# Two half-row products and cut masks for the attention scores of an eight-core transformer block

## The edit

Full scores are two products, a coarse one of 48 rows and a fine one of 50 rows (48 and the two rows of the shift), each at partitions 0 to 63 for even heads and 64 to 127 for odd heads. Coarse and fine rows lie in two planes of the same tile. The masks are split into the upper and the lower 64 contraction rows, for which identity and masks are stored twice, the second time rolled by 64 rows; the part whose mask is zero in half its columns runs over the other half alone. The constant rows of zeros are no longer needed. The diff, with what only counts semaphores left out:

```diff
@@ -87,12 +87,13 @@
+    both = (lambda x: np.stack([x, np.roll(x, P // 2, axis=0)], axis=1))
-        "c_identb": ident.astype(bf), "c_mask_s": mask_s, "c_mask_t": mask_t, "c_heads": heads,
+        "c_identb": both(ident.astype(bf)), "c_mask_s": both(mask_s), "c_mask_t": both(mask_t), "c_heads": heads,
...
@@ -110,14 +111,9 @@
-def parity(x, odd):
-
-    return x[:, odd * GH // 2:(odd + 1) * GH // 2]
-
-
-def place_of(head):
-
-    return head % 2 * GH // 2 + head // 2
+def plane(x, fine):
+
+    return x[:, fine * GH // 2:(fine + 1) * GH // 2]
...
@@ -145,8 +141,7 @@
-        self.identb = sb("identb", [P, P], BF16)
-        self.mask_s, self.mask_t = sb("mask_s", [P, P], BF16), sb("mask_t", [P, P], BF16)
+        self.identb, self.mask_s, self.mask_t = (sb(name, [P, 2, P], BF16) for name in ("identb", "mask_s", "mask_t"))
...
@@ -170,15 +165,14 @@
-                rows = parity(dst[row:row + 3 * D], odd).rearrange("q b t -> q (b t)")
+                rows = plane(dst[row:row + 3 * D], fine).rearrange("q b t -> q (b t)")
-    def constant_rows(self, pool, gpsimd, q, k, before):
-
-        for n, (dst, value) in enumerate(((parity(k[SHIFT[0]], 0), 1.0), (parity(q[0:D], 1), 0.0),
-                                          (parity(k[0:D], 1), 0.0), (parity(k[SHIFT[1]], 1), 1.0))):
-            gpsimd.memset(dst, value).then_inc(self.s_ones, 1)
-            pool.wait_ge(self.s_ones, before + n + 1)
+    def constant_rows(self, pool, gpsimd, k, before):
+
+        for odd in range(2):
+            gpsimd.memset(plane(k[SHIFT[odd]], 1), 1.0).then_inc(self.s_ones, 1)
+            pool.wait_ge(self.s_ones, before + odd + 1)
...
@@ -622,13 +616,13 @@
-STACKED = ((0, 0, 0), (1, 64, 0), (0, 3 * D, 1), (1, D, 1))
+STACKED = ((0, 0, 0), (1, 64, 0), (0, 2, 1), (1, 66, 1))
-SHIFT = (slice(6 * D, 6 * D + 2), slice(0, 2))
-WIDE = SHIFT[0].stop
-FULL = (slice(0, 6 * D + 2), slice(0, 64 + 3 * D))
+FINE = (slice(0, 2 + 3 * D), slice(64, 66 + 3 * D))
+SHIFT = (slice(0, 2), slice(64, 66))
+WIDE = SHIFT[1].stop
...
@@ -659,21 +653,31 @@
     return [bank[:, odd, 0:each * width].rearrange("p (a s) -> p a s", a=each) for odd in range(2)]
 
 
+def triangle(nc, banks, identb, mask, spans):
+
+
+    each = banks[0].shape[1]
+    for part, span in enumerate(spans):
+        for odd in range(2):
+            rows, kept = slice(odd * P // 2, (odd + 1) * P // 2), int(odd != part)
+            moving = mask[rows, kept, span].rearrange("p (o t) -> p o t", o=1)
+            mm = nc.tensor.matmul(banks[odd][:, :, span], identb[rows, kept], moving.broadcast_to([P // 2, each, moving.shape[2]]),
+                                  start=False, stop=part == 1, skip_group_check=True)
+    return mm
+
+
 def row_units(nc, bank, u, q, k, mask_s, identb):
 
     i, heads, c0, c1 = RU[u]
     banks = row_banks(bank, len(heads), c1 - c0)
     diagonal = c1 == (i + 1) * P
-    for x in range(len(heads) // 2):
+    for x, first in enumerate(heads[::2]):
         for odd in range(2):
-            c, head = COARSE[odd], place_of(heads[2 * x + odd])
-            mm = nc.tensor.matmul(banks[odd][:, x], q[c, head, i * P:(i + 1) * P], k[c, head, c0:c1], start=(x == 0),
+            mm = nc.tensor.matmul(banks[odd][:, x], plane(q, 0)[COARSE[odd], first // 2, i * P:(i + 1) * P],
+                                  plane(k, 0)[COARSE[odd], first // 2, c0:c1], start=(x == 0),
                                   stop=not diagonal and x == len(heads) // 2 - 1, skip_group_check=True)
     if diagonal:
-        mask = mask_s[:].rearrange("p (o s) -> p o s", o=1).broadcast_to([P, len(heads) // 2, P])
-        for odd in range(2):
-            mm = nc.tensor.matmul(banks[odd][:, :, i * P - c0:c1 - c0], identb[:], mask, start=False, stop=True,
-                                  skip_group_check=True)
+        mm = triangle(nc, [b[:, :, i * P - c0:c1 - c0] for b in banks], identb, mask_s, (slice(0, P), slice(P // 2, P)))
     return mm
...
@@ -1093,18 +1097,16 @@
                 t0 = max(j * P - h * HALF, 0)
                 diag, width, each = j >= 4 * h, HALF - t0, len(heads) // 2
                 banks = [score[k % RING][:, x, 0:each * width].rearrange("p (a t) -> p a t", a=each) for x in range(2)]
-                for y in range(each):
-                    for x in range(2):
-                        head = heads[each * x + y]
-                        c, place_ = FULL[head % 2], place_of(head)
-                        mm = nc.tensor.matmul(banks[x][:, y], kst[n % SLOTS][c, place_, j * P:(j + 1) * P],
-                                              qst[n % SLOTS][c, place_, h * HALF + t0:(h + 1) * HALF], start=(y == 0),
-                                              stop=not diag and y == each - 1, skip_group_check=True)
+                q, key = qst[n % SLOTS], kst[n % SLOTS]
+                for y, first in enumerate(heads[::2]):
+                    for fine, rows_of in enumerate((COARSE, FINE)):
+                        for odd in range(2):
+                            mm = nc.tensor.matmul(banks[odd][:, y], plane(key, fine)[rows_of[odd], first // 2, j * P:(j + 1) * P],
+                                                  plane(q, fine)[rows_of[odd], first // 2, h * HALF + t0:(h + 1) * HALF],
+                                                  start=(y == 0 and not fine), stop=fine == 1 and not diag and y == each - 1,
+                                                  skip_group_check=True)
                 if diag:
-                    mask = mask_t[:].rearrange("p (o t) -> p o t", o=1).broadcast_to([P, each, P])
-                    for x in range(2):
-                        mm = nc.tensor.matmul(banks[x][:, :, 0:P], identb[:], mask, start=False, stop=True,
-                                              skip_group_check=True)
+                    mm = triangle(nc, [b[:, :, 0:P] for b in banks], identb, mask_t, (slice(0, P // 2), slice(0, P)))
                 mm.then_inc(s_unit, 1)
 
             def values(n, v):
...
@@ -1174,7 +1176,7 @@
-                nc.vector.tensor_copy(parity(qst[n % SLOTS][SHIFT[0]], 0)[:, :, half(h)],
+                nc.vector.tensor_copy(plane(qst[n % SLOTS][SHIFT[0]], 1)[:, :, half(h)],
...
@@ -1239,7 +1241,7 @@
-                nc.scalar.copy(parity(qst[n % SLOTS][SHIFT[1]], 1)[:, :, half(h)],
+                nc.scalar.copy(plane(qst[n % SLOTS][SHIFT[1]], 1)[:, :, half(h)],
...
@@ -1308,7 +1310,7 @@
-                    tile_of(n, v)[:, heads[0]:heads[-1] + 1, t0:HALF].rearrange("p (b a) t -> p b a t", a=each),
+                    tile_of(n, v)[:, heads[0]:heads[-1] + 1, t0:HALF].rearrange("p (a b) t -> p b a t", b=2),
...
@@ -1374,7 +1376,7 @@
-                hi, lo = (shp[:, c, :, SHIFT[0].start + s::-SHIFT[0].start] for s in range(2))
+                hi, lo = (shp[:, c, :, s::SHIFT[1].start] for s in range(2))
...
@@ -1396,9 +1398,9 @@
-                pool.wait_ge(s_ones, 10 + n)
+                pool.wait_ge(s_ones, 6 + n)
-                early.constant_rows(pool, nc.gpsimd, qst[i], kst[i], 3 + 4 * i)
+                early.constant_rows(pool, nc.gpsimd, kst[i], 3 + 2 * i)
```

More of the change, by code:

```diff
@@ L488, in _ @@
                 elif n == 0:
-                    early.constant_rows(pool, nc.gpsimd, early.q0, early.k0, 0)
+                    early.constant_rows(pool, nc.gpsimd, early.k0, 0)
                 else:
                     pool.wait_ge(s_tp, NT)
-                    early.constant_rows(pool, nc.gpsimd, early.q1, early.k1, 4)
+                    early.constant_rows(pool, nc.gpsimd, early.k1, 2)
             nc.gpsimd.memset(early.shp[:], 0.0).then_inc(early.s_ones, 1)
-            pool.wait_ge(early.s_ones, 9)
+            pool.wait_ge(early.s_ones, 5)
         @block.tensor
@@ L1048, in denominators @@
                 if (n, h) == (0, 0):
-                    pe.wait_ge(s_ones, 11)
+                    pe.wait_ge(s_ones, 7)
                 for v in terms:
@@ L1068, in shifts @@
                         c = x * HALF + i * P
-                        mm = nc.tensor.transpose(miscb[0:WIDE, c:c + P], shp[:, h * TB // 2 + i, x], identb[:])
+                        mm = nc.tensor.transpose(miscb[0:WIDE, c:c + P], shp[:, h * TB // 2 + i, x], identb[:, 0])
                 mm.then_inc(s_misc, 1)
@@ L1131, in _ @@
                         pe.wait_ge(s_vg[x // 2 % 2], 16 * (x // 4 + 1))
-                        pe.wait_ge(s_ones, 3 + 4 * SLOTS if x > 1 else 8)
+                        pe.wait_ge(s_ones, 3 + 2 * SLOTS if x > 1 else 4)
                         pe.wait_ge(s_sheven, 2 * x + 1)
```

## What the kernel has to compute

```python
s = jnp.einsum('bthd,bshd->bhts', q, k) * scale
s = jnp.where(mask, s, NEG)          # mask: lower triangle, T x T
a = jax.nn.softmax(s, axis=-1)
o1 = jnp.einsum('bhts,bshd->bthd', a, v1)
o2 = jnp.einsum('bhts,bshd->bthd', a, v2)
...
attn_freq = f1 - lambda_full * f2    # f1, f2: rfft of the two sets' outputs
...
out = attn @ Wout
```

## The kernel as it stood

| | |
|---|---|
| time, median of 3 runs | 584.21 us (583.38 to 584.72) |
| span of the profiled execution, slowest core | 581.1 us (576.0 to 581.1 over the cores) |
| TensorE busy | 510.8 us, 88% |
| VectorE busy | 429.5 us, 74% |
| GpSimd busy | 361.8 us, 62% |
| ScalarE busy | 301.4 us, 52% |
| full scores (L1100), 384 matmuls | 88.1 us busy |
| coarse scores (L670), 336 matmuls | 49.4 us busy |
| masks of the full scores (L1106), 192 matmuls | 29.9 us busy |
| masks of the coarse scores (L675), 168 matmuls | 27.0 us busy |

### Its profile

How to read it: one execution, slowest core, us unless ns; L and a number is a source line. 1 busy time by engine, 2 the same in 40 slices (tenths; PEclk the granted TensorE clock), 3 DMA queues, 4 the chain that set the end, 5 groups by cost and what they waited for, 6 DMA issues and landing times. The chain is left out here.

```text
span 581.1 us, 9284 instructions; the slowest of 8 cores (576.0 to 581.1 us)
## 1 busy us (share of the span) xinstructions
PE 510.8 (88%) x3504; PEld 287.8 (50%) x3504; DVE 429.5 (74%) x631; ACT 301.4 (52%) x460; POOL 361.8 (62%) x253
## 2 busy tenths in 40 slices
PE   2699899698989999799999899998785899999875
PEld 1587676333423544224444245443444677866653
DVE  5776396588989777858778986756169899988545
ACT  2263221575776768477766668588563323332211
POOL 2240359679899999998489671977140145666620
PEclk9999899999999999989999999999997999999878
DMA  7916913620700714200906700000030920100000
GB/s 191 294 56 230 232 45 127 144 39 1 182 2 2 200 37 104 78 0 15 223 1 150 251 1 2 1 1 1 28 81 22 257 85 19 37 2 1 0 1 36
DMA packets 30162, 46.18 MB, mean 79 GB/s; under 512 B 5443, under 2 KB 17347, under 8 KB 30118
## 3 DMA queue, kind: packets, MB, share of 16 engines
q1 hardware_dynamic: 28822, 43.36, 27.5%
q10 hardware_dynamic: 1296, 2.23, 1.1%
HBM read 33.51 MB, written 12.06 MB: 78 GB/s over the span
## 5 line engine op out<-in xcount | busy, mean ns | idle before, releaser
L688 DVE TENSOR_REDUCE nm<-score 128x2 f32<-128x1024 f32 (+3 forms) x140 | 151.7, 1112 | 37.1 <-PE score L670 21.1
L1310 ACT ACTIVATE plain<-score 128x1024 f32<-128x1024 f32 (+1 forms) x112 | 97.5, 901 | 34.9 <-PE score L1100 18.6
L1364 POOL TENSOR_TENSOR base<-base,plain 128x2048 f32<-128x2048 f32 x22 | 99.6, 4527 | 13.5 <-PE acc L1120 9.1
L1100 PE MATMUL score<-q,k 98*128 98x512 bf16 (+7 forms) x384 | 88.1, 330 | 5.8 <-DVE nm L688 2.3
L1162 DVE TENSOR_TENSOR base<-base,plain 128x1536 f32<-128x1536 f32 (+1 forms) x30 | 62.4, 2080 | 9.5 <-PE acc L1120 4.2
L1310 ACT ACTIVATE base<-score 128x1024 f32<-128x1024 f32 x48 | 48.7, 1027 | 19.8 <-PE score L1106 14.1
L670 PE MATMUL score<-k,q 48*128 48x512 bf16 (+3 forms) x336 | 49.4, 334 | 6.0 <-DVE nm L688 2.7
L1120 PE MATMUL acc<-plain,vg 128*32 128x512 f32 (+3 forms) x576 | 50.8, 464 | 1.2 <-ACT plain L1310 1.1
L1100 PEld LDWEIGHTS score<-q,k 112*128 112x128 bf16 (+1 forms) x384 | 28.3, 98 | 43.3 <-DVE nm L688 17.2
L670 PEld LDWEIGHTS score<-k,q 48*128 48x128 bf16 x336 | 13.6, 93 | 48.9 <-issue 21.2
L1466 POOL TENSOR_TENSOR m_rstd<-m_rstd,m_half 128x1 f32<-128x1 f32 x10 | 6.4, 636 | 49.0 <-DVE m_rstd L1462 49.0
(11 more groups left out here) (302 smaller groups left out, 1183.9 us busy)
## 6 DMA issues: line engine op xcount, KB each, us to landing
q<-piece_scratch SPq DMA_DIRECT2D x32, 192.0 KB, 4.7
k<-piece_scratch SPq DMA_DIRECT2D x32, 192.0 KB, 5.9
piece_scratch<-n_pieces SPq DMA_DIRECT2D x12, 256.0 KB, 3.8
piece_scratch<-raws SPq DMA_DIRECT2D x6, 512.0 KB, 4.3
raws<-in_W_in SPq DMA_DIRECT2D x4, 768.0 KB, 11.0
q<-in_query SPq DMA_DIRECT2D x8, 256.0 KB, 5.0
v_scratch<-ys ACTq DMA_DIRECT2D x8, 256.0 KB, 3.9
vg<-v_scratch SPq DMA_DIRECT2D x4, 512.0 KB, 6.6
```

Source lines behind the costliest of these rows:

```text
L688: return vec.tensor_reduce(out, src, AX.X, ALU.max, negate=True)
L1100: mm = nc.tensor.matmul(banks[x][:, y], kst[n % SLOTS][c, place_, j * P:(j + 1) * P], qst[n % SLOTS][c, place_, h * HALF + t0:(h + 1) * HA ...
L1310: nc.scalar.activation(tile_of(n, v)[:, heads[0]:heads[-1] + 1, t0:HALF].rearrange("p (b a) t -> p b a t", a=each), score[k % RING][:, :, ...
L1364: nc.gpsimd.tensor_tensor(total, total, tile_of(n, v)[:, :, t0:HALF], ALU.add)\
```

## Timing with the edit

The edit hardly moved the run time (-0.46%).

The changed kernel takes 581.08 us (580.24 to 582.14, 6 runs), the kernel before beside it 583.78 us (583.15 to 584.72, 6 runs): a ratio of 0.9954, with a 95% interval of 0.9942 to 0.9965. It is faster by 2.7 us, or 0.46%, where 10.7 us were forecast.

The account below looks back on a forecast made before the run. Attention was taken to be bound mainly by TensorE, GpSimd and VectorE close behind in places. Fewer switches and smaller masks save some 17 us, about 10 kept, giving 573.5 us, range 565 to 583.

Parts of the forecast that it names:

- The mechanism on TensorE: In attention, score products in different array halves run side by side (0.32 us, not 0.43); each change of form costs 0.11.
- strongest objection: 744 more matmuls can't issue fast enough: 0.05 us on 384 half-row pairs gives back 19 us, about 586; slower 0.08.
- The saving: TensorE in attention: 1.0 us from switches, 0.2 to 0.3 from masks, together 1.2 per 21.6 us, some 17 over 320.
- nine passages fewer in 21.6 us: Attention, 299.76 to 321.40 us: 24 switches of array form before, 15 after, 9 x 0.11 = 1.0 us saved.
- the discount: Where GpSimd and VectorE are at 90% and more, the static order waits for them; about 10 of 17 us kept.

## Review

### Why the change brought 2.7 us where 10.7 were forecast

Attention is here the stretch from the start of the first exponential to the start of the last, averaged over the eight cores of a profile; the span of a die is the median of its four cores'.

**The mechanism on TensorE was read rightly.** The forecast said that products in different halves of the array run side by side, and that each passage between half-row, full-row and 32-column products costs 0.11 us. The records of attention give a median of 0.22 us from a full-row product of 512 columns to the next full-row one and 0.31 to a half-row one, so a passage costs 0.09 us. The forecast's strongest objection, that the added half-row products can't be issued fast enough, did not come true: eight of 128 columns took 0.23 us, four full-row ones 0.22. With the masks alone put back to full rows, 263 more passages and a few us of mask columns added 26.4 us of TensorE time and made the kernel 1.4% slower than it had been before the change. The Trainium skill, TensorEngine Tiling (Array Packing), section Tiling Modes, says that changing the tiling mode, and not just the tile, drains the engine. By that rule each change of form has a price and a change of half none; the trace agrees, with 0.09 us for the one, and 0.003 to 0.005 us from start to start for two products in different halves.

**The saving was put too high, by the count and the price.** The forecast took nine passages fewer in 21.6 us for the whole 320 us, which makes 133; the records of attention have 110 fewer (331 to 221). At 0.09 instead of 0.11 us they are worth 10 us, not 14 to 15. TensorE's busy time in attention fell by 9 to 10 us (280.9 to 271.9 in the profile of the measured comparison, and 271.2 when the changed kernel was run once more), and by 12 us where the other engines had been relieved of most of their additions, against the 17 of the forecast.

**The step that failed is the discount: "I keep about 10 us".** The forecast saw that GpSimd and VectorE were busy for over 90% of some stretches, and still let more than half of the saving through. Of 9 us, attention kept 0.5 (0.8 of 9.7 when the changed kernel was run once more). That is the main cause of the outcome: GpSimd's and VectorE's work held attention almost as tightly as TensorE's did. It was shown by cutting the additions of exponentials on both of those engines to an eighth of their columns, in the old and in the changed kernel. Attention then took 288.1 and 281.3 us, 6.8 us apart, where it is 297.9 and 297.3 uncut. With GpSimd's additions cut alone it was 294.4 and 289.3, 5.1 us apart. These additions therefore account for some 6 us of what attention lost. They are not all of it: with both cut TensorE had 12 us less to do and attention was 6.8 us shorter. On one core TensorE then idled 5.1 us more than in the old kernel with the same cuts, and 2.7 of these were waits for exponentials that had not yet freed a score buffer; no run took that link away.

How a saving is lost can be read on one core of each kernel whose first exponential starts at the same time to 0.01 us (107.32 and 107.31). Timeline of the kernel before, two of GpSimd's additions, the exponential behind them, and TensorE:

```profile
129.88 9.15 POOL L1364 TENSOR_TENSOR base<-base,plain 128x2048 f32<-128x2048 f32 x2
...
134.81 0.39 PE L670 MATMUL score<-k,q 48*128 48x512 bf16 x2
...
137.36 1.28 PE L1120 MATMUL acc<-plain,vg 128*32 128x384 f32 x16
...
139.15 0.60 ACT L1310 ACTIVATE plain<-score 128x512 f32<-128x512 f32 x1 [2.01 <-POOL base L1364]
...
139.79 0.43 PE L1120 MATMUL acc<-plain,vg 128*32 128x128 f32 x8 [1.15 <-ACT plain L1310]
```

And of the changed kernel, from an execution in which no core fell to a clock of 0.81:

```profile
129.93 9.13 POOL L1366 TENSOR_TENSOR base<-base,plain 128x2048 f32<-128x2048 f32 x2
...
134.39 0.39 PE L676 MATMUL score<-k,q 48*128 48x512 bf16 x2
...
136.67 1.28 PE L1122 MATMUL acc<-plain,vg 128*32 128x384 f32 x16
...
139.17 0.60 ACT L1312 ACTIVATE plain<-score 128x512 f32<-128x512 f32 x1 [2.63 <-POOL base L1366]
139.82 0.43 PE L1122 MATMUL acc<-plain,vg 128*32 128x128 f32 x8 [1.87 <-ACT plain L1312]
```

At 134 us the changed kernel's TensorE is 0.42 us ahead, and 0.69 us at the value products at 136.67 (137.36 before). Then the exponential waits for the tile that GpSimd still adds from, TensorE waits for the exponential, and both kernels go on at the same time, 139.8 us. The brackets hold the whole gain: 1.87 us of waiting instead of 1.15. A wait of 1.15 us in the profile before, ended by GpSimd's work, was the sign that what TensorE saved ahead of it would be lost there.

The releaser of a wait is only the next link: TensorE's wait stands under ScalarE (`ACT plain`), and ScalarE's own line leads on to GpSimd. The same chain explains why TensorE's waits before the change looked harmless: 17 us in 298. They were short, but spread over the stage, and at them another engine sets the time.

**A spell of low clock took a little more back.** Busy times of the same core from 134 us on (length; PE, PEld, DVE, ACT, POOL; granted clock, DMA share, GB/s), before and then changed:

```profile
134.00:141.00 7.00, 5.55 (x65) 2.39 (x54) 5.44 (x5) 1.71 (x3) 6.92 (x3) 1.00 0.00 0
141.00:145.00 4.00, 3.61 (x36) 1.21 (x33) 4.00 (x5) 2.12 (x4) 2.23 (x3) 1.00 0.87 180
```

```profile
134.00:141.00 7.00, 4.73 (x84) 2.47 (x78) 5.92 (x4) 1.70 (x3) 6.92 (x3) 1.00 0.00 0
141.00:145.00 4.00, 4.00 (x30) 0.77 (x26) 4.00 (x5) 1.42 (x2) 2.22 (x3) 0.57 0.83 205
```

GpSimd's 6.92 us are the same. TensorE did 4.73 us of work where it had done 5.55, and then its granted clock fell to the 1.2 GHz level for 3.4 us. This happened on 7 of 8 cores in one profile of the changed kernel and on 5 of 8 in the other, on none before and on none with the cut additions. The four other cores had as little to do and kept the clock; one of them:

```profile
135.42:142.42 7.00, 4.73 (x76) 2.15 (x70) 5.66 (x4) 2.26 (x3) 6.92 (x3) 1.00 0.00 0
142.42:146.42 4.00, 3.32 (x48) 1.18 (x43) 3.87 (x4) 1.50 (x2) 3.25 (x3) 1.00 0.54 138
```

So the shorter work alone does not decide it, and what does is open. Its price can be read: from the 19th exponential to the 45th these four cores took 49.3 to 49.4 us and the twelve others 50.0 to 50.3, so 0.7 to 1.0 us, and nothing of it came back later in attention. By these figures attention would, as an estimate, have kept 1.2 to 1.3 us without it instead of 0.5 and 0.8, which leaves the main cause as it is.

**What was gained lies mostly ahead of attention.** From the first row product to the first exponential, cores took 45.0 us before and 43.1 us in the execution of the changed kernel at full clock, 1.9 us less where attention was 0.8 us shorter (44.1 in the profile of the measured comparison, part of it at 0.81). This stretch holds row products with masks between projections, and no additions of exponentials. Whether that is why the gain comes through here was not tried by a run.

**The clock ahead of attention took part of that.** In the profile of the measured comparison all cores of the changed kernel ran at 0.81 for 27 to 34 us between 35 and 79 us, and the time from the first projection to the first exponential was 89.0 us, as in the kernel before (89.1), against 86.4 in another profile of the changed kernel at full clock: 2.6 us. When the changed kernel was run once more, and that stretch stayed at 1.00 in the profile, it was 5.9 us faster than the one before, not 2.7. All six timed runs of the measured comparison had a mean granted clock of 0.952 to 0.966 on their cores, against 0.964 to 0.973 in the profile without the 0.81; that the clock explains the rest of the difference is likely, but where in the run it was lower is recorded for one of the six only. The Trainium skill, TensorE: Matmul & The Clock Gate, section Seeing it yourself, tells of a limiter of 13/16 (0.8125) on a die when three or more of its cores run dense matmuls, held while the load lasts. The level agrees. But all eight cores of the kernel before ran the same projections without it, so here the measurement decides: it comes in some executions and not in others.

**What stays open.** Part of both differences lies not in the average core but in the slowest, which sets the time. In the six runs of the measured comparison the average core of the changed kernel took 577.2 to 578.0 us and its slowest 1.1 to 2.9 us more; in the eight fastest later runs of the kernel before the average core took 578.3 to 579.5 us and the slowest 2.9 to 4.9 us more. So, by these figures, little over 1 us of the 2.7 is in the average core. When the changed kernel was run once more, 2.6 of the 5.9 us were not in the median die (3.3 us): the slowest core stood 4 us above the average before and 1.5 us after. Of 24 profiled cores of old kernels (the kernel before and its two variants) 5 fell to the 1.2 GHz level for 3.4 or 6.8 us between 65 and 75 us, and those took 46.2 to 47.5 us for the stretch ahead of attention instead of 44.6 to 45.2; of 24 cores of the changed kernel and its cut variants at full clock only one did. That fits a slowest core that lags less, but no run was made to single it out. Nor was it tried whether another order of the units lets more of the saving through.

### What to carry to other kernels

A saving on the busiest engine is worth only what reaches past the next engine's hold. Before pricing it, follow each of that engine's waits back through the engine that it names to the one that engine waited for, and take what is saved between two such waits as lost if the wait ends at the same time whatever TensorE does. Here TensorE was busy for 94% of attention and GpSimd for 96% of it from 148 to 270 us, and attention kept 0.5 of the 9 us saved on TensorE.

Keep neighbouring matmuls in one form of the array. A full-row mask between half-row products costs two pauses of 0.09 us. Masks of full rows brought 263 such pauses and more columns, and turned a gain into a loss of 1.4%.

### What the runs showed of the hardware that was not expected

VectorE's additions got faster when only GpSimd's were cut to an eighth of their columns. VectorE's additions on core 4 in attention (line, operation, shapes, count; busy us, mean ns; idle before), the kernel before and then the same kernel with GpSimd's cut:

```profile
L1162 DVE TENSOR_TENSOR base<-base,plain 128x1536 f32<-128x1536 f32 (+1 forms) x30 | 63.2, 2106 | 9.5 <-PE acc L1120 4.2 <-ACT plain L1310 4.1
```

```profile
L1162 DVE TENSOR_TENSOR base<-base,plain 128x1536 f32<-128x1536 f32 (+1 forms) x30 | 52.6, 1754 | 9.5 <-PE acc L1120 4.2 <-ACT plain L1310 4.1
```

The same 30 instructions take 1754 ns on average instead of 2106, 10.6 us less, although nothing in them changed. So cutting GpSimd's work relieves VectorE too, and the two cuts are not independent. In the kernel before, two of VectorE's additions start at 136.81 us, while GpSimd adds until 139.03. The timeline of the two, then the first of them alone, and then one of the same shape that starts at 111.6 us with no addition of GpSimd beside it:

```profile
136.81 6.04 DVE L1162 TENSOR_TENSOR base<-base,plain 128x1536 f32<-128x1536 f32 x2
...
L1162 DVE TENSOR_TENSOR base<-base,plain 128x1536 f32<-128x1536 f32 x1 | 3.8, 3829 | 0.0
...
L1162 DVE TENSOR_TENSOR base<-base,plain 128x1536 f32<-128x1536 f32 x1 | 1.7, 1748 | 0.0
```

The Trainium skill, SBUF — State Buffer, section SBUF: two separate sides, says that VectorE with two operands in SBUF and a GpSimd instruction that reads SBUF lock one pair of ports for a whole instruction, and the other waits. The trace agrees: the addition that starts beside GpSimd's is 2.1 us longer, about the 2.2 us that GpSimd's addition still had to run.
